# Attention scores' row maxima from fp32 rows in four row groups of TensorE, and a new order of the work on all engines

## The chip, the cores and the metric

The kernel runs on the 8 NeuronCores of one Trainium2 chip (two dies of four cores). Each core works on 2 of the 16 batch rows; the cores don't exchange anything. The metric is the device time of the slowest core in microseconds: 218.35 us as the median of 3 runs (217.46 to 218.42).

## The reference, cut to what matters

Two transformer layers on x [16, 256, 128], each an attention and a feed-forward part, with layer norms and modulation. The change is in the first one:

```python
# x: [B, L=256, D=128], H = 16 heads, dh = 8
h = layernorm(x) * (1 + ca) + sa
q, k, v = split(h @ Wqkv + bqkv, 3)                   # per head [L, 8]
content = einsum('bhid,bhjd->bhij', q, k)
rel = einsum('bhid,rd->bhir', q, rel_emb)             # rel = pad(rel, one column on the left)[..., :L]
scores = (content + rel) / sqrt(dh)
attn = softmax(scores, axis=-1)                       # row maximum taken out before exp
x = x + ga * ((attn @ v) @ Wout + bout)
# then: 16 experts, gated, weighted by the top 4 of a router; then layer 1: phases, cumulative sums over
# time ("memory") and Wo; then a gated mix of each token with the one before
```

## The kernel before, in words

All tiles of a core stay in SBUF. Activations stand transposed, features on the 128 partitions and the 256 tokens of one batch row in the free dimension; b = 0 and b = 1 are the two rows of a core. Each engine has a list of calls written out by hand (at the end of its block), and runs it strictly in that order; `need` and `wait_ge` put semaphore waits ahead of a call. Thus the order of each engine is a plain list in the program.

The first attention goes like this, for each row b. `head_1` to `head_6` transpose x, normalise it and make q and k (tile `qk`, fp32, partition 16 d + h for head h and component d; the relative term is added to k) and v (`vt`). For the scores, the kernel wants each head's 8 components on neighbouring partitions, and fp32 products at the price of bf16. So `qk` is cut into three bf16 parts (`part`, `rest`, `part_2`, `rest_2`; tile `qk_part`), and 18 DMAs copy the parts to partitions 32 to 103 of the tiles `q_rows`, `k_rows` (9 products of parts x 8 components; row 0's stand in the memory of `sc_all`, row 1's in `rows_1`). `heads_hot` writes 32 more partitions, which in the second pass take the row maximum out of the scores.

First pass: `scores(b, n)`, eight calls of four heads each, makes the scores of 128 tokens with all 256 in PSUM, 1024 columns a call, and VectorE's `maxima(b, n)` takes the maximum of each row. Row 0's calls use the two halves of `ring` in turn, row 1's the tile `side` alone, so that each call of row 1 waits for the maximum before it. `split_max`, `turn_max`, `copy_max` and `rows_of_max` turn the maxima and write them into `q_rows`. Second pass: `scores_t(b, n)` makes the transposed scores less maximum, ScalarE's `exps` the exponentials, and `values` multiplies them with v, four heads in four groups of 32 PSUM partitions. Row 1's first pass stands in between the calls of row 0's second pass. `turn_values`, `attn_norm`, `attn_out_1` and `attn_out_2` end the attention; `norm_mean`, `norm_variance`, `norm_deviation` are the layer norm behind it and `router` chooses experts.

After that come the experts (`gate_up`, `down_pair` on TensorE, `gate_clip`, `bend` on ScalarE, `expert_pair` on GpSimd, `up_first`, `last_first` on VectorE), with row 1's attention between those of row 0, then the second layer (`phases`, `phase_values`, `memory_wo` on TensorE, `memory_a` to `memory_s` on VectorE and `memory_in`, `memory_out` on GpSimd) and the last mix. `angles` are steps of VectorE that prepare the sines of fixed rotors (tile `rotors`, free until ScalarE writes it at 102.75 us); they only have to be done before that. `warm(n, bank)` are n matmuls of the identity whose result nobody reads, put where TensorE would stand idle.

DMAs from SBUF to SBUF are issued by SyncE (`spread`) and, for row 0's keys, by ScalarE (`spread_keys`); behind them in SyncE's queue stand the loads of the expert weights (`wgu`, `wdown`) and of `wo`, `wk`, `wv`.

## Time and profile before

| | us |
|---|---|
| median of 3 runs | 218.35 (217.46 to 218.42) |
| the profiled execution: its own time | 218.45 |
| its span, slowest core (core 3) | 216.7 |
| the other cores | 210.6 to 216.5 |
| busy: TensorE, VectorE, ScalarE, GpSimd | 175.7, 164.8, 120.0, 80.3 |
| row 0's first pass, from the first scores to the last maximum | 30.4 to 40.6 |
| row 0's second pass and row 1's first pass | 42.9 to 61.5 |
| row 1's second pass begins | 63.6 |
| experts begin | 79.2 |

The times of the last four lines are those of the span, on core 3. In the page PE is TensorE, PEld its weight loads, DVE is VectorE, ACT ScalarE, POOL GpSimd and SP SyncE; SPq and ACTq are the queues from which they issue DMAs. An fp32 matmul leaves two records in the trace, each with its weight load; a bf16 matmul leaves one. A record's duration holds the tail in which its results drain, which lies over the next one.

### The profile page before, as it was taken

What the parts mean: (1) busy time and instruction counts of PE and PEld (TensorE: products, weight loads), DVE (VectorE), ACT (ScalarE), POOL (GpSimd) and SP (SyncE); (2) the same over time, 40 slices, a digit from 0 to 9 for tenths busy, and PEclk for the clock granted to TensorE, in tenths of its full rate; (3) what the DMA queues carried; (4) which work ended last, traced back from release to release, by engine and by line L of the source; (5) the groups of instructions that cost most, each with busy time, mean ns of one, the idle gap of its engine ahead of it and who ended that gap; (6) DMA issues with size and microseconds to landing.
All of it is one profiled execution on the core that took longest, in us unless ns stands there. A gap on an engine that the chain in (4) does not pass through costs nothing.

```text
span 216.7 us, 2857 instructions; the slowest of 8 cores (210.6 to 216.7 us)
## 1 busy us (share of the span) xinstructions
PE 175.7 (81%) x950; PEld 136.1 (63%) x950; DVE 164.8 (76%) x315; ACT 120.0 (55%) x190; POOL 80.3 (37%) x73
## 2 busy tenths in 40 slices
PE   0289685889889999989999896595399966999892
PEld 0269472746655468887687775474378745888681
DVE  7766539745763988768985399999999999999231
ACT  3712179859236979579879979574245206250031
POOL 8101050000020002764037741807659965776010
PEclk9999999669996999999999999679569997699999
DMA  4802523598700000000000000000000000000000
GB/s 75 217 10 77 143 64 99 129 294 253 254 4 3 0 0 0 3 0 2 0 3 0 0 2 0 2 0 0 0 5 0 0 0 0 3 0 0 0 24 24
DMA packets 11887, 9.14 MB, mean 42 GB/s; under 512 B 1201, under 2 KB 10850, under 8 KB 11874
## 3 DMA queue, kind: packets, MB, share of 16 engines
q1 hardware_dynamic: 9984, 8.27, 13.6%
q10 hardware_dynamic: 1890, 0.70, 1.6%
q8 instruction: 7, 0.11, 0.2%
q14 instruction: 6, 0.05, 0.1%
HBM read 6.35 MB, written 0.26 MB: 31 GB/s over the span
## 4 chain that ended last, share of the span: by engine, by line
PE 52%; DVE 28%; issue 9%; ACT 5%; POOL 4%; DVEq 0%; POOLq 0%; ACTq 0%
PE ring L779 8%; PE pb L834 7%; PE pa L795 5%; DVE smax L1704 4%; PE ring L684 3%; DVE prod L1829 2%; PE pb L697 2%; PE pa L697 2%; POOL gsc L425 2%; PE side L809 2%; PE ring L735 2%; PE side L527 2%; PE side L655 2%; DVE ring L1848 2%; DVE pa L1848 2%
## 5 line engine op out<-in xcount | busy, mean ns | idle before, releaser
L779 PE MATMUL ring<-ht,wgu 128*128 128x256 f32 x128 | 30.6, 384 | 1.4 <-ACT upc L1258 1.0
L779 PEld LDWEIGHTS ring<-ht,wgu 128*128 128x128 f32 x128 | 24.4, 196 | 5.1 <-ACT gsc L1245 1.9
L834 PE MATMUL pb<-prod,wo 128*128 128x256 f32 x80 | 22.4, 428 | 0.3 <-POOL prod L442 0.3
L425 POOL TENSOR_TENSOR gsc<-gsc,rows 128x512 f32<-128x512 f32 x8 | 12.8, 1608 | 18.8 <-ACT gsc L1251 18.7
L834 PEld LDWEIGHTS pb<-prod,wo 128*128 128x128 f32 x80 | 17.0, 217 | 3.9 <-POOL prod L442 0.7
L398 POOL TENSOR_TENSOR rstd<-veps,mhalf 128x2 f32<-128x2 f32 x8 | 6.7, 838 | 31.4 <-DVE veps L1657 20.1
L442 POOL TENSOR_TENSOR prod<-prod,rotors 128x512 f32<-128x512 f32 x12 | 15.5, 1299 | 6.2 <-DVE prod L1842 4.8
L425 POOL TENSOR_TENSOR gsc<-gsc,sc_all 128x512 f32<-128x512 f32 x8 | 10.0, 1273 | 20.8 <-ACT gsc L1251 20.8
L795 PE MATMUL pa<-upc,wdown 128*128 128x256 f32 x64 | 17.7, 417 | 0.0
L434 POOL TENSOR_TENSOR prod<-o_raw,rotors 128x512 f32<-128x512 f32 x12 | 16.6, 1398 | 2.3 <-PE pb L834 1.9
L1245 ACT ACTIVATE gsc<-ring,gub_t 128x256 f32<-128x256 f32 x32 | 13.4, 473 | 4.8 <-PE ring L779 2.5
L809 PE MATMUL side<-hb,wk 128*128 128x256 f32 x32 | 10.7, 465 | 5.8 <-DVE frac L1805 4.3
L1704 DVE TENSOR_REDUCE smax<-side 128x4 f32<-128x1024 f32 x8 | 9.8, 1222 | 6.8 <-PE side L655 6.8
L1195 ACT ACTIVATE prob<-ring 128x1024 f32<-128x1024 f32 x12 | 11.9, 1021 | 4.8 <-PE ring L684 4.7
L795 PEld LDWEIGHTS pa<-upc,wdown 128*128 128x128 f32 x64 | 13.0, 208 | 2.4 <-DVE upc L1784 0.3
L1829 DVE TENSOR_TENSOR_SCAN prod<-keep,prod 128x512 f32<-128x512 f32 x8 | 11.6, 1471 | 1.4 <-POOL prod L434 1.4
L417 POOL TENSOR_TENSOR x<-xt,ya 128x256 f32<-128x256 f32 x2 | 1.5, 726 | 30.0 <-ACT ya L1215 30.0
L1784 DVE SCALAR_TENSOR_TENSOR upc<-upc,gsc 128x512 f32<-128x512 f32 x12 | 9.9, 826 | 3.4 <-POOL gsc L425 3.4
L809 PEld LDWEIGHTS side<-hb,wk 128*128 128x128 f32 x32 | 6.9, 231 | 8.3 <-DVE frac L1805 5.6
L1251 ACT ACTIVATE gsc<-gsc,gate_top 128x512 f32<-128x512 f32 x16 | 11.6, 727 | 0.2
L1151 ACT ACTIVATE hb<-centb 128x256 f32<-128x256 f32 x4 | 1.7, 419 | 18.2 <-DVE centb L1652 18.2
L1704 DVE TENSOR_REDUCE smax<-ring 128x4 f32<-128x1024 f32 x8 | 9.2, 1217 | 3.3 <-PE ring L655 3.3
(318 smaller groups left out, 436.6 us busy)
## 6 DMA issues: line engine op xcount, KB each, us to landing
wgu<-_L_ffn_gate_up_proj_dram SPq DMA_DIRECT2D x1, 2048.0 KB, 11.7
rows<-qk_part SPq DMA_DIRECT2D x18, 64.0 KB
upc<-in_L_wmod_dram SPq DMA_DIRECT2D x2, 384.0 KB, 6.0
sc_all<-qk_part SPq DMA_DIRECT2D x9, 64.0 KB
sc_all<-qk_part ACTq DMA_DIRECT2D x9, 64.0 KB
wo<-in_L_attn_Wo_dram SPq DMA_DIRECT2D x1, 512.0 KB, 12.9
wk<-in_L_attn_Wk_dram SPq DMA_DIRECT2D x1, 512.0 KB, 6.8
wv<-in_L_attn_Wv_dram SPq DMA_DIRECT2D x1, 512.0 KB, 8.0
```

The source lines that it names most:

```text
L425: pool.tensor_tensor(gsc[:, n % NG, :], gsc[:, n % NG, :], sca, ALU.mult).then_inc(S["gsc"], 1)
L434: pool.tensor_tensor(prods[g][:, n - 1, :], val[:, h, :], t[:, 2 * c:2 * c + 2, :].rearrange("p k t -> p (k t)"), ALU.mult).then_inc(S["in ...
L442: pool.tensor_tensor(prods[g][:, n - 1, :], prods[g][:, n - 1, :], t[:, 2 * c:2 * c + 2, :].rearrange("p k t -> p (k t)"), ALU.mult).then_ ...
L779: last = mm(ring[:, n % 2, g * 512 + j * L:g * 512 + (j + 1) * L], lhsT=wgu[:, 2 * n + j, g:2 * D:2], rhs=ht[:, b, :], start=True, stop=Tr ...
L795: last = mm(pa[:, 0:L], lhsT=wdown[:, 2 * n + j, :], rhs=upc[:, n % NU, j * L:(j + 1) * L], start=False, stop=(n == 7 and j == 1), skip_gr ...
L809: last = mm(pb_k[:, j * L:(j + 1) * L], lhsT=wk[:, (2 * c + j) * P:(2 * c + j + 1) * P], rhs=hb[:, b, 1:L + 1], start=True, stop=True, ski ...
L834: last = mm(pb[:, 0:L], lhsT=wo[:, (n - 1) // 2, 2 * c + j, :], rhs=prods[(b * CC + c) % 3][:, n - 1, j * L:(j + 1) * L], start=(c == 0 an ...
L1195: af(prob[:, n % NPT, :, :].rearrange("p i q -> p (i q)"), probability_bank(b, n), ACT.Exp).then_inc(S["prob"], 1)
L1245: af(gsc[:, n % NG, j * L:(j + 1) * L], ring[:, n % 2, j * L:(j + 1) * L], ACT.Relu, scale=-1.0, bias=gub_t[:, 0, 2 * n + j:2 * n + j + 1] ...
L1251: af(gsc[:, n % NG, :], gsc[:, n % NG, :], ACT.Silu, scale=-ALPHA, bias=gate_top[:, 0:1]).then_inc(S["silu"], 1)
L1704: nc.vector.tensor_reduce(smax[:, n // 4, 4 * (n % 4):4 * (n % 4) + 4], spread_bank(b, n).rearrange("p (h k) -> p h k", h=4), AX_X, ALU.ma ...
L1829: nc.vector.tensor_tensor_scan(prods[g][:, n - 1, :], keep[:, :], prods[g][:, n - 1, :], 0.0, ALU.mult, ALU.add).then_inc(S["cu" + str(n)], 1)
```

## The change

The first pass of both rows no longer uses the bf16 parts. Four DMAs a row (`spread_full`) copy the fp32 `qk` into `full_rows`, which lies in the memory of `rotors`: heads h with h % 4 = r go to the partitions 32 r to 32 r + 7, so that each of the four row groups of the array holds four heads with 8 components each. `scores_first` (row 0) makes the scores of four heads with four fp32 matmuls from two row groups in turn, each group writing one PSUM bank of `ring`. Row 1's pass is cut into 16 half calls (`scores_half`): two matmuls of one row group into one bank of `side`, and `maxima_half` reads that bank alone, so a half call waits for the maximum two half calls before it. The second pass is computed as before, from parts and rows; its 36 DMAs all stand on SyncE's queue now, behind the `spread_full` of their row, and `spread_keys` is gone. `heads_hot(0)` and the Exp table load change places on ScalarE. And the lists of TensorE, VectorE, ScalarE and GpSimd have a new order from start to end, with the same calls otherwise.

```diff
+            def spread_full(b):
+                need(sp, "q_sb", b, 1)
+                need(sp, "k_sb", b, 1)
+                for r in range(4):
+                    sp.dma_start(full_rows[32 * r:32 * r + DH, b, :, :, :].rearrange("p s n l -> p s (n l)"),
+                                 qk[r:P:4, b, :, :].rearrange("p n l -> p (n l)")).then_inc(SET["full" + str(b)], 16)
...
-            spread(0)
-            spread(1)
+            spread_full(0)
+            spread(0, 0)
+            spread(0, 1)
+            spread(0, 2)
+            spread_full(1)
+            spread(1, 0)
+            spread(1, 1)
+            spread(1, 2)
...
-            def scores(b, n):
+            def scores_half(n, i):
+                if n == 0 and i == 0:
+                    pe.wait_ge(SET["full1"], 16 * 4)
...
+                need(pe, "half_max", 0, 2 * n + i - 1)
+                for j in (2 * i, 2 * i + 1):
+                    r, s = heads_of(n % 4)[j]
+                    last = mm(side[:, j * L:(j + 1) * L], lhsT=full_rows[32 * r:32 * r + DH, 1, s, 0, (n // 4) * P:(n // 4 + 1) * P],
+                              rhs=full_rows[32 * r:32 * r + DH, 1, s, 1, :], start=True, stop=True, skip_group_check=True)
+                last.then_inc(S["half_ps"], 1)
+
+            def scores_first(b, n):
                 if n == 0:
-                    rows_landed(b)
-                    pe.wait_ge(*upto("act", "hot_" + str(b)))
+                    pe.wait_ge(SET["full" + str(b)], 16 * 4)
...
-                for j in range(4):
-                    h = 4 * (n % 4) + j
-                    last = mm(spread_bank(b, n)[:, j * L:(j + 1) * L], lhsT=q_rows[b][0:KR, h, (n // 4) * P:(n // 4 + 1) * P],
-                              rhs=k_rows[b][0:KR, h, :], start=True, stop=True, skip_group_check=True)
+                heads = heads_of(n % 4)
+                for j in (0, 2, 1, 3):
+                    r, s = heads[j]
+                    last = mm(spread_bank(b, n)[:, j * L:(j + 1) * L], lhsT=full_rows[32 * r:32 * r + DH, b, s, 0, (n // 4) * P:(n // 4 + 1) * P],
+                              rhs=full_rows[32 * r:32 * r + DH, b, s, 1, :], start=True, stop=True, skip_group_check=True)
...
+        def heads_of(u):
+            return [(r, 2 * (u // 2) + s) for r in (2 * (u % 2), 2 * (u % 2) + 1) for s in range(2)]
...
+            def maxima_half(n, i):
+                need(dve, "half_ps", 0, 2 * n + i + 1)
+                u = n % 4
+                top = smax[:, n // 4, :].rearrange("p (a c g r) -> p a g r c", a=2, c=2, g=2)
+                nc.vector.tensor_reduce(top[:, u // 2, u % 2, i, :], side[:, 2 * i * L:2 * (i + 1) * L].rearrange("p (c k) -> p c k", c=2),
+                                        AX_X, ALU.max).then_inc(S["half_max"], 1)
```

TensorE, the end of row 0's head and its first pass, before. L635 is `head_6`, L618 `head_3`, L627 `head_5`, L573 `turn_ffn`, L735 `warm`, L557 `turn_inv`, L655 `scores`, L665 `turn_max`:

```order
L635 MATMUL pa<-wqkv_v,hta 128x128 x2
L618 MATMUL pb<-ident,xn 128x128 x2
L627 MATMUL pb<-hta,wqk 128x256 x2
L573 MATMUL pa<-ident,gsc 128x128 x3
L735 MATMUL side<-ident 128x128 x7
L557 MATMUL pb<-ident,inv_c 128x128 x2
L655 MATMUL ring<-sc_all 128x256 x4
L635 MATMUL side<-wqkv_v,hta 128x128 x2
L655 MATMUL ring<-sc_all 128x256 x4
L735 MATMUL side<-ident 128x128 x4
L655 MATMUL ring<-sc_all 128x256 x24
L735 MATMUL side<-ident 128x128 x6
```

The same place now (L635 is `head_3`, L652 `head_6`, L644 `head_5`, L680 `scores_first`, L590 `turn_ffn`, L574 `turn_inv`, L761 `warm`, L690 `turn_max`):

```order
L635 MATMUL pb<-ident,xn 128x128 x2
L652 MATMUL pa<-wqkv_v,hta 128x128 x2
L644 MATMUL pb<-hta,wqk 128x256 x2
L652 MATMUL side<-wqkv_v,hta 128x128 x2
L680 MATMUL ring<-rotors 128x256 x8
L590 MATMUL pa<-ident,gsc 128x128 x3
L680 MATMUL ring<-rotors 128x256 x16
L574 MATMUL pb<-ident,inv_c 128x128 x2
L680 MATMUL ring<-rotors 128x256 x8
L761 MATMUL side<-ident 128x128 x11
L690 MATMUL ring<-identb,mpart 32x128 x2
```

The scores follow the head of row 1 directly; `turn_ffn` and `turn_inv` have moved behind the second and the sixth call, and the warm-ups behind the last.

TensorE, row 0's second pass with row 1's first pass in it, before (L684 is `scores_t`, L697 `values`, L707 `turn_values`):

```order
L655 MATMUL side<-rows_1 128x256 x4
L684 MATMUL ring<-sc_all 128x256 x12
L655 MATMUL side<-rows_1 128x256 x4
L697 MATMUL pa<-prob,vt 32x256 x8
L684 MATMUL ring<-sc_all 128x256 x8
L655 MATMUL side<-rows_1 128x256 x4
L697 MATMUL pa<-prob,vt 32x256 x8
L684 MATMUL ring<-sc_all 128x256 x4
L655 MATMUL side<-rows_1 128x256 x4
L684 MATMUL ring<-sc_all 128x256 x4
```

The same stretch now (L710 is `scores_t`, L665 `scores_half`, L723 `values`):

```order
L710 MATMUL ring<-sc_all 128x256 x4
L665 MATMUL side<-rotors 128x256 x4
L710 MATMUL ring<-sc_all 128x256 x8
L665 MATMUL side<-rotors 128x256 x4
L710 MATMUL ring<-sc_all 128x256 x4
L723 MATMUL pa<-prob,vt 32x256 x8
L710 MATMUL ring<-sc_all 128x256 x4
L665 MATMUL side<-rotors 128x256 x4
L723 MATMUL pa<-prob,vt 32x256 x8
L665 MATMUL side<-rotors 128x256 x2
L710 MATMUL ring<-sc_all 128x256 x8
L665 MATMUL side<-rotors 128x256 x4
```

Row 1's matmuls now stand in nine visits, seven of four matmuls (two half calls) and two of two; from `(3, 1), (4, 0)` on the two half calls of a visit belong to different calls.

VectorE in the same stretch, now (L1738 is `maxima_half`, L1622 `angles`, L1760 and L1764 `attn_norm`, L1745 and L1747 `split_max`):

```order
L1738 TENSOR_REDUCE smax<-side 128x2 x2
L1622 SCALAR_TENSOR_TENSOR prod<-prod 128x1024
L1738 TENSOR_REDUCE smax<-side 128x2 x4
L1622 SCALAR_TENSOR_TENSOR prod<-prod 128x1024
L1738 TENSOR_REDUCE smax<-side 128x2
L1622 SCALAR_TENSOR_TENSOR prod<-prod 128x1024
L1738 TENSOR_REDUCE smax<-side 128x2 x4
L1622 SCALAR_TENSOR_TENSOR prod<-prod 128x1024
L1738 TENSOR_REDUCE smax<-side 128x2 x2
L1760 RECIPROCAL rden<-ring 128x32
L1764 TENSOR_TENSOR o_tok<-ring,rden 128x128 x2
L1738 TENSOR_REDUCE smax<-side 128x2 x3
```

Four steps of `angles` stand between the half maxima; before, all six stood behind row 1's first pass.

## Rows read from the trace of the kernel before

**Rows 1.** The page, sections 1 and 2: busy time, and TensorE's clock in 40 slices.

```profile
PE 175.7 (81%) x950; PEld 136.1 (63%) x950; DVE 164.8 (76%) x315; ACT 120.0 (55%) x190; POOL 80.3 (37%) x73
...
PEclk9999999669996999999999999679569997699999
```

**Rows 2.** The page, section 4: the chain of waits that ended last, by engine.

```profile
PE 52%; DVE 28%; issue 9%; ACT 5%; POOL 4%; DVEq 0%; POOLq 0%; ACTq 0%
```

**Rows 3.** Timeline to 32: start, duration (us), engine, line, operation, tiles, [idle before, releaser].

```profile
16.10 0.42 DVE L1690 TENSOR_TENSOR qk<-ring,relb 128x256 f32<-128x256 f32 x1
...
17.27 6.72 SPq L338 DMA_DIRECT2D sc_all<-qk_part  x9
...
17.48 2.56 PE L527 MATMUL side<-c_t,upc 128*128 128x2 f32 x12
...
20.30 1.22 PE L635 MATMUL pa<-wqkv_v,hta 128*128 128x128 f32 x4
...
24.25 2.08 PE L627 MATMUL pb<-hta,wqk 128*128 128x256 f32 x4 [0.74 <-ACT hta L1170]
...
26.75 2.27 PE L735 MATMUL side<-ident 128*128 128x128 f32 x14
...
29.09 0.69 POOL L393 TENSOR_TENSOR inv_c<-t_col,mhalf 128x2 f32<-128x2 f32 x1
...
30.38 0.60 PE L655 MATMUL ring<-sc_all 104*128 104x256 bf16 x4
```

**Rows 4.** Timeline, 30 to 54: row 0's first pass and the begin of its second.

```profile
31.02 8.01 DVE L1704 TENSOR_REDUCE smax<-ring 128x4 f32<-128x1024 f32 x7 [3.32 <-PE ring L655]
...
31.71 1.06 PE L735 MATMUL side<-ident 128*128 128x128 f32 x8
...
39.07 0.61 SPq L341 DMA_DIRECT2D rows<-qk_part  x1
39.34 1.22 DVE L1704 TENSOR_REDUCE smax<-ring 128x4 f32<-128x1024 f32 x1
...
41.36 0.36 PE L665 MATMUL ring<-identb,mpart 128*32 128x128 bf16 x2
...
42.17 0.35 PEld L655 LDWEIGHTS side<-rows 104*128 104x128 bf16 x4 [0.68 <-DMA rows<-qk_part]
...
42.91 1.03 PE L684 MATMUL ring<-sc_all 104*128 104x256 bf16 x8
```

**Rows 5.** Windows: stretch, length, busy time by engine, granted clock, DMA share, GB/s.

```profile
42.90:63.50 20.60, 18.56 (x160) 11.57 (x160) 12.88 (x18) 10.58 (x14) 0.72 (x1) 0.92 0.71 217
...
45.00:48.20 3.20, 3.20 (x24) 1.27 (x23) 1.23 (x1) 1.51 (x2) 0.00 (x0) 0.50 1.00 307
...
66.00:69.00 3.00, 3.00 (x23) 1.15 (x22) 1.56 (x2) 1.64 (x3) 0.00 (x0) 0.52 0.02 5
79.20:119.90 40.70, 39.14 (x192) 32.10 (x191) 30.66 (x81) 33.46 (x58) 18.26 (x15) 1.00 0.00 1
125.00:198.70 73.70, 58.89 (x231) 47.71 (x230) 72.73 (x93) 33.36 (x62) 45.23 (x35) 0.84 0.00 1
```

**Rows 6.** Timeline of TensorE: `values` about 49.7, its first records alone, and `gate_up`.

```profile
49.67 0.42 PE L697 MATMUL pa<-prob,vt 128*32 128x256 f32 x4
...
49.67 0.16 PEld L697 LDWEIGHTS pa<-prob,vt 128*32 128x32 f32 x8 [0.21 <-issue]
49.67 1.07 PE L697 MATMUL pa<-prob,vt 128*32 128x256 f32 x16
...
88.33 3.62 PE L779 MATMUL ring<-ht,wgu 128*128 128x256 f32 x16
```

**Rows 7.** VectorE: groups by shape (busy, mean ns), and its timeline about 106.

```profile
L1704 DVE TENSOR_REDUCE smax<-side 128x4 f32<-128x1024 f32 x8 | 9.8, 1222 | 6.8 <-PE side L655 6.8
...
106.07 3.22 DVE L1616 TENSOR_SCALAR wo<-wo,cols 128x128 f32<-128x128 f32 x16
...
109.81 0.48 DVE L1797 SCALAR_TENSOR_TENSOR x<-pa,mods,x 128x256 f32<-128x256 f32 x1
```

More of the change, by code:

```diff
@@ L888, in _ @@
             turn_bias()
+            head_3(1)
             head_6(0)
-            head_3(1)
             head_5(1)
+            head_6(1)
+            scores_first(0, 0)
+            scores_first(0, 1)
             turn_ffn()
+            scores_first(0, 2)
+            scores_first(0, 3)
+            scores_first(0, 4)
+            scores_first(0, 5)
+            turn_inv()
+            scores_first(0, 6)
+            scores_first(0, 7)
             warm(7, pb_k)
-            turn_inv()
-            scores(0, 0)
@@ L896, in _ @@
[L896 to L897 removed]
             warm(4, pb_k)
[L899 to L904 removed]
+            turn_max(0)
             warm(6, pb_k)
[L906 to L907 removed]
             scores_t(0, 0)
+            scores_half(0, 0)
+            scores_half(0, 1)
             scores_t(0, 1)
             scores_t(0, 2)
[L911 removed]
+            scores_half(1, 0)
@@ L923, in _ @@
             scores_t(0, 7)
-            scores(1, 4)
-            values(0, 5)
+            scores_half(4, 1)
+            scores_half(5, 0)
             values(0, 6)
             values(0, 7)
-            scores(1, 5)
+            scores_half(5, 1)
+            scores_half(6, 0)
             turn_values(0)
+            scores_half(6, 1)
+            scores_half(7, 0)
             warm(4, spare)
-            scores(1, 6)
             attn_out_1(0)
+            scores_half(7, 1)
             attn_out_2(0)
-            scores(1, 7)
+            turn_max(1)
@@ L1019, in _ @@
             norm_mean(1, "3")
-            warm(3, ring[:, 0, 512:1024])
             phase_values(0, 3)
@@ L1930, in _ @@
             maxima(0, 5)
+            mix_weights()
             maxima(0, 6)
+            maxima(0, 7)
+            inverse_roots()
+            split_max(0)
             head_6(1)
-            maxima(0, 7)
-            split_max(0)
             rows_of_max(0)
-            maxima(1, 0)
-            maxima(1, 1)
-            maxima(1, 2)
-            inverse_roots()
-            maxima(1, 3)
-            maxima(1, 4)
-            maxima(1, 5)
+            maxima_half(0, 0)
+            maxima_half(0, 1)
+            angles(1, 0)
+            maxima_half(1, 0)
+            maxima_half(1, 1)
+            maxima_half(2, 0)
+            maxima_half(2, 1)
+            angles(1, 1)
+            maxima_half(3, 0)
+            angles(2, 0)
+            maxima_half(3, 1)
+            maxima_half(4, 0)
+            maxima_half(4, 1)
+            maxima_half(5, 0)
+            angles(2, 1)
+            maxima_half(5, 1)
+            maxima_half(6, 0)
             attn_norm(0)
-            maxima(1, 6)
-            maxima(1, 7)
+            maxima_half(6, 1)
+            maxima_half(7, 0)
+            maxima_half(7, 1)
             split_max(1)
+            rows_of_max(1)
             centre(0, "2")
-            rows_of_max(1)
+            angles(3, 0)
             epsilon(0, "2")
             scale(0, "2")
-            angles(1, 0)
+            angles(3, 1)
             route(0)
             route_2(0)
-            angles(1, 1)
-            angles(2, 0)
-            angles(2, 1)
-            angles(3, 0)
-            angles(3, 1)
             angles_clip(0)
+            angles_clip(1)
+            angles_abs()
+            up_first(0, 0)
             attn_norm(1)
-            angles_clip(1)
-            up_first(0, 0)
-            angles_abs()
             up_first(0, 1)
```

392 lines of the change are left out of this document (188 added, 204 removed).

## The prediction, made before the changed kernel ran

> **What bounds the kernel now.** The busy lines and the granted clock come first [rows 1]: TensorE is busy 81% of the span and VectorE 76%, so no single engine is the bound all through. The chain that ended last [rows 2] is TensorE for 52% and VectorE for 28%. The reader is then to walk the timeline of the first 43 us, because the change starts there. Row 0's q and k stand in `qk` at 16.10 + 0.42 = 16.52, but its first scores matmul begins at 30.38 [rows 3]. In between lie the three bf16 parts, nine copies from SyncE's queue (17.27 to 23.99), nine from ScalarE's, and then `turn_inv`, which TensorE holds ahead of the scores and which waits for GpSimd's 29.09 + 0.69. The eight maxima of row 0 then run on VectorE without a gap: seven in 8.01 us, the eighth ends at 40.56, and the second pass starts at 42.91 [rows 4]. From there to the second pass of row 1, 42.9 to 63.5, TensorE is busy 18.56 of 20.60 us, and 3.20 us of that run at half the clock (granted 0.50) [rows 5]. From 79.2 to 119.9 it is busy 39.14 of 40.70: the expert stage is TensorE's. After 125 VectorE is (72.73 of 73.70 us). So an earlier start helps only as far as TensorE's added work, up to 119.9, leaves of it.
>
> **The head.** The span is 216.7 us and the profiled execution took 218.45, 0.1 above the median of the three runs; the sum is made against 218.45. Row 0's first pass no longer needs parts or maxima of GpSimd: it needs four copies of `qk`. SyncE issued nine in 6.72 us, 0.75 each [rows 3], so four are out at 16.52 + 3.0 = 19.5, and with some 2 us to land (an estimate from row 1's copies: the last issue ended at 39.68, and TensorE waited for it until 42.17 [rows 4]) they are there by 22. That is not the last thing: TensorE now has `head_3(1)`, `head_6(0)`, `head_5(1)` and `head_6(1)` ahead. The modulations end at 20.04; with bias, transposes and `head_6(0)` (1.22) this is 22.0, ScalarE's `hta` adds 0.65, `head_5(1)` 2.08, `head_6(1)` half of 1.22 more [rows 3]: 25.4. The first call of four fp32 matmuls: 0.43 each at the full clock (eight in 3.62 with a tail of 0.17 [rows 6]), twice that at half pace. Two row groups write two PSUM banks, so two run together: 0.86 + 0.17 or 1.72 + 0.17. `head_5(1)` took 2.08 for two, half pace, and the warm-up matmuls from 26.75 on turned to the full pace in their middle, so I take the slow one for the first call only: maxima start at 27.3, not 31.02, 3.7 earlier. Then a half of the ring is used in turn by VectorE (8.01/7 = 1.14) and by TensorE (1.03 and two hand-overs of about 0.1), 2.4 for two calls, 1.2 a call; 8 x 1.2 = 9.6, plus `mix_weights` 0.7 of which half hides. Before it was 9.5. The last maximum ends at 37.2; `inverse_roots` (0.41) and the split (0.40) follow, 38.0. TensorE has eleven warm-ups between its last scores and `turn_max`, 0.27 each (four in 1.06 [rows 4]), 2.9 us after about 35.7: 38.6. So `turn_max` is at 38.6 instead of 41.36 and the second pass 2.7 us earlier, at 40.2. **Head: -2.7.** What would be late next: the copies of the spread. All 18 now go through SyncE behind the four: 22 x 0.65 to 0.75 from 16.52 is 30.8 to 33, landed by 36, 4 us ahead of use. Queued behind on SyncE are 22 copies for row 1 (the first four, needed at 40.6, out by 34 to 36; the rest by 45 to 50, needed at 62), then the expert weights, which before followed row 1's last copy at 39.7 and now go out up to 10 us later, needed at 79. ScalarE loses its nine issues and gets the 3.6 us `heads_hot(0)` instead, idle time both.
>
> **Row 1's first pass.** Removed: eight calls of four bf16 matmuls, 0.43 each back to back (0.60 with the tail, row at 30.38 [rows 3]), 3.4 us. Added: 32 fp32 matmuls in nine visits, seven of a pair of half calls and two of one half. A half is two matmuls of one row group, 0.86. A pair takes 0.86 if the two groups overlap at once, 1.29 if only neighbours in program order do, 1.72 if not at all. No row of before has two row groups; the nearest is `values`, column groups: eight fp32 matmuls in 1.07 where one after another would be 3.45, four records starting within 0.04 us [rows 6]. I take 0.90 for a pair, near that row: 7 x 0.9 + 1.7 = 8.0, so +4.6, with +4.3 and +10.3 as ends (7.7 or 13.8, less 3.4). Each visit also changes between the full array and row groups: in before the weight loader idles 0.21 us ahead of `values`, about 0.1 of it lost [rows 6]; 14 more changes are +1.4 (0 to 2.9). The Trainium skill ("TensorEngine Tiling (Array Packing)", Key Properties) says that changing the tiling mode drains TensorE; the trace shows such a gap of 0.21. By a full drain of 0.21 at each it would be +2.9. VectorE's 16 half maxima (eight full ones took 9.8 [rows 7]; half as long plus overhead, 10.6) and four of the `angles` (1024 fp32 columns each like a full maximum, so 1.2 each, 4.9) fit beside 20 us of TensorE.
> **Sum for row 1's pass: +6.0**, between +4.3 and +13.2.
>
> **What pays it back.** The denser TensorE should not fall to half pace at 45 to 48.2: 3.20 at granted 0.50 is 1.6 us of work lost [rows 5], -1.6 (0 if it falls again). Idle time of TensorE in that stretch, 20.60 - 18.56 = 2.0, is filled: -1.8 (0 to -2.0). The fall at 66 to 69 (0.52, 1.4 lost) may stay, as TensorE still waits for the row of maxima there: half, -0.7. Four of the six `angles` are gone from 66 to 79, which brings `up_first` ahead of a VectorE backlog, and 1.56 us of idle time in 79.2 to 119.9 can go: -0.9 (0 to -1.5). Steps that only change places later (GpSimd's, the memory stage) I cost at nothing: VectorE does the same work there, in one unbroken row, and it hides them.
> Total: -2.7 + 6.0 - 1.6 - 1.8 - 0.7 - 0.9 = **-1.7**, 218.45 - 1.7 = 216.75. Against the median I say **216.8**.
>
> **Rivals.** (a) No change: the pair overlaps only between neighbours, 1.29. That is 7 x 0.4 = +2.8; about 1 us of it falls into waits that the forecast counts as filled otherwise: 218.5. For it: the two halves of a pair stand in the order r, r, r', r', not alternating as in row 0's pass. Against: the records of `values` also stand two by two and still start by fours. (b) Slower: bank by bank, a pair does not overlap at all, 1.72, since the second matmul of a half waits for its own row group and the other bank's half waits for its maximum. +5.7, less 1 for waits: 221.5. It decides from a pair of about 1.5 on; then the stretch from the second pass of row 0 to that of row 1 grows from 20.6 to some 27 us. (c) Row groups do not overlap at all, in row 0's pass either: 4 x 0.43 = 1.72 a call instead of 1.2 is +4.2 in the head on top of (b): 225.7. The page "TensorE: Matmul & The Clock Gate" of the Trainium skill, Part 3, speaks against (c): it gives 3.07 times for four row groups; no row here shows it. (d) The late order loses: `memory_weights` (3.22 for the weights and some 0.7 more) stood ahead of `experts_out(0)`, which ran at 109.81 [rows 7]. It now stands between `centre(0, "3")` and `epsilon(0, "3")`: the mean is 2.5 us earlier, the variance waits up to 3.9. If the phases of row 0 start 1.5 to 3 us later than the rest allows, the memory stage of VectorE moves with them: 219.6. The other way round it is a gain of the same kind.
>
> **Numbers.** Half a per cent, 1.1 us, is what a measurement of this kernel can tell from no change: 217.26 to 219.44. Forecast 0.40, and 0.03 for (d) turned round: faster 0.43. (a) 0.27: same. (b) 0.18, (c) 0.05, (d) 0.07: slower 0.30. The low end takes every bound at its good side: pair 0.86, half-pace stretches gone (-3.0), head -3.5, idle filled, no drain: 213.8. The high end reaches (b) with its waits, 221.8; (c) is left out. The forecast's own range, which also holds (a), is 215.2 to 218.8.
>
> **What the profile of the changed kernel would show.** Right: first fp32 scores at about 25.5, first maximum at 27.3 and one each 1.2 us; `turn_max(0)` near 38.6 and the second pass near 40.2; pairs of half calls in 0.9 to 1.1 us including the tail; no granted clock of 0.5 between 40 and 50; row 1's second pass near 64 and the first `gate_up` near 78. Wrong: maxima 1.7 us apart (row groups in turn); pairs of 1.7 us; a wait on the copies of `rotors` or `sc_all`; the half pace staying through row 0's first pass, which would make each of its calls 1.9 us and the head 2 us later than before; or a `phases(0, 0)` later than 119.9 in spite of an earlier `gate_up`.

## The result, and the profile after

The changed kernel takes 235.20 us as the median of 4 runs (234.99 to 235.39); the kernel before, run beside it, takes 218.38 us (217.46 to 220.01). The ratio is 1.076, with a 95% interval of 1.066 to 1.086: 16.8 us slower, where 1.6 us faster was forecast, and outside the range given. The profiled execution took 235.12 us, its span on the slowest core (core 6) 233.0 us. Some executions of a kernel fall into a slower state of the chip; in the sets of experiments below, a single number in brackets behind a median is the median without them.

The page of the changed kernel: busy time, TensorE's clock in 40 slices, and two groups of section 5 (to be read beside [rows 1] and [rows 7]).

```profile
PE 195.8 (84%) x1014; PEld 147.2 (63%) x1014; DVE 166.2 (71%) x323; ACT 120.3 (52%) x190; POOL 80.8 (35%) x73
...
PEclk9999999977555599999999999999959999979999
...
L1738 DVE TENSOR_REDUCE smax<-side 128x2 f32<-128x512 f32 x16 | 10.4, 687 | 15.9 <-PE side L665 15.9
...
L665 PE MATMUL side<-rotors 8*128 8x256 f32 x64 | 15.4, 552 | 0.0
```

TensorE is busy 20.1 us longer, the other engines as long as before. In the first half of the clock row stand two slices of 7 and four of 5, where before there were three slices of 6. VectorE waits 15.9 us for the half calls of row 1 (L665), while TensorE has no idle time before them: TensorE became the bound there.

Where the 16.7 us between the two profiled executions (218.45 and 235.12) went, by the starts of the stages on the slowest core of each. The times of before are those of core 3, those of after of core 6.

| stage begins | before | forecast | after | after less before, of the stage that ended |
|---|---|---|---|---|
| first scores of row 0 | 30.4 | 25.4 | 25.4 | -5.0 |
| second pass of row 0 | 42.9 | 40.2 | 44.4 | +6.5 |
| second pass of row 1 | 63.6 | 64 | 79.2 | +14.1 |
| experts (`gate_up`) | 79.2 | 78 | 95.4 | +0.6 |
| `phases(0, 0)` | 119.9 | not after 119.9 | 136.1 | 0 |
| last mix, its last call begins | 213.7 | | 230.0 | +0.1 |

All of the loss is there before the experts begin. The head, first: the changed kernel's timeline of core 6 from the first scores on (L680 `scores_first`, L1730 its maxima, L690 `turn_max`, L710 `scores_t`), columns as in [rows 3].

```profile
25.39 2.10 PE L680 MATMUL ring<-rotors 8*128 8x256 f32 x16
...
27.52 2.36 DVE L1730 TENSOR_REDUCE smax<-ring 128x4 f32<-128x1024 f32 x2 [1.59 <-PE ring L680]
28.80 3.21 PE L680 MATMUL ring<-rotors 8*128 8x256 f32 x16 [0.47 <-DVE smax L1730]
30.92 2.36 DVE L1730 TENSOR_REDUCE smax<-ring 128x4 f32<-128x1024 f32 x2 [1.04 <-PE ring L680]
32.20 3.21 PE L680 MATMUL ring<-rotors 8*128 8x256 f32 x16 [0.20 <-DVE smax L1730]
...
36.49 2.32 PE L680 MATMUL ring<-rotors 8*128 8x256 f32 x16
...
42.72 0.28 PE L690 MATMUL ring<-identb,mpart 128*32 128x128 bf16 x2
...
44.37 0.60 PE L710 MATMUL ring<-sc_all 104*128 104x256 bf16 x4
```

A line holds two calls (16 records, eight matmuls). The first two need not wait and lie in different row groups, so they overlap; the later pairs take 3.21 us with the tail, about 1.7 a call without waits, twice the forecast's 0.86. VectorE gets its maxima two by two with 1.04 us of waiting between, so that two calls take 3.4 us instead of 2.4. That is core 6, and cores 3 and 5 look the same. On the other five cores the first two calls are shorter, as the clock rose during them, but it fell again before 30. On core 0 (the records of the first two calls, then two windows: length, busy time of PE, PEld, DVE, ACT, POOL, granted clock):

```profile
25.39 1.58 PE L680 MATMUL ring<-rotors 8*128 8x256 f32 x16
...
28.00:31.00 3.00, 2.71 (x18) 1.92 (x20) 2.60 (x3) 3.00 (x8) 1.52 (x2) 0.79 0.42 111
31.00:43.00 12.00, 12.00 (x61) 9.44 (x60) 7.57 (x12) 4.58 (x4) 0.00 (x0) 0.50 0.46 98
```

Then row 1's pass, between row 0's second pass and `values` (L723); the half calls are L665. TensorE of core 6:

```profile
44.91 1.14 PE L665 MATMUL side<-rotors 8*128 8x256 f32 x8
45.98 1.05 PE L710 MATMUL ring<-sc_all 104*128 104x256 bf16 x8
...
53.15 1.07 PE L723 MATMUL pa<-prob,vt 128*32 128x256 f32 x16
...
57.03 2.08 PE L665 MATMUL side<-rotors 8*128 8x256 f32 x8
59.04 1.94 PE L723 MATMUL pa<-prob,vt 128*32 128x256 f32 x16
...
69.67 2.08 PE L665 MATMUL side<-rotors 8*128 8x256 f32 x8
71.68 2.08 PE L761 MATMUL ring<-ident 128*128 128x128 f32 x8
```

A pair of half calls is 8 records: 1.14 us with its tail at first, 2.08 later; the sixteen records of `values`, which the change doesn't touch, go from 1.07 to 1.94 with it. From about 55 on everything on TensorE runs at half pace, and no line here has an idle time before it. The windows of that core (length, busy time of PE, PEld, DVE, ACT, POOL, then the granted clock) say the same:

```profile
44.40:79.20 34.80, 34.73 (x190) 20.26 (x188) 17.25 (x28) 13.88 (x14) 0.73 (x1) 0.61 0.48 144
79.20:95.40 16.20, 15.59 (x135) 9.02 (x134) 9.96 (x26) 13.13 (x17) 0.70 (x1) 0.90 0.01 2
95.40:136.10 40.70, 39.78 (x200) 33.37 (x200) 28.32 (x80) 34.67 (x59) 19.70 (x15) 1.00 0.00 1
```

TensorE is busy 34.73 of 34.80 us and is granted 0.61 on average. The other cores begin the second pass of row 1 at 71.1 to 75.9; all of them are granted 0.50 to 0.56 between 65 and 75. The time is that of the slowest core, so it pays for the longest of these holes.

### The profile page after: what moved, and what is told of

It reads as the page before. It is cut to its first block and busy times, and to the rows that moved or that the text cites. A ratio compares the mean times of both kernels' runs of the same rounds, so it can differ in the third digit from the quotient of the medians.

```text
span 233.0 us, 3003 instructions; the slowest of 8 cores (222.1 to 233.0 us)
## 1 busy us (share of the span) xinstructions
PE 195.8 (84%) x1014; PEld 147.2 (63%) x1014; DVE 166.2 (71%) x323; ACT 120.3 (52%) x190; POOL 80.8 (35%) x73
## 5 line engine op out<-in xcount | busy, mean ns | idle before, releaser
L860 PE MATMUL pb<-prod,wo 128*128 128x256 f32 x80 | 20.8, 408 | 2.0 <-DVE prod L1907 1.3
L1738 DVE TENSOR_REDUCE smax<-side 128x2 f32<-128x512 f32 x16 | 10.4, 687 | 15.9 <-PE side L665 15.9
L459 POOL TENSOR_TENSOR prod<-prod,rotors 128x512 f32<-128x512 f32 x12 | 15.9, 1334 | 13.8 <-DVE prod L1876 9.2
L860 PEld LDWEIGHTS pb<-prod,wo 128*128 128x128 f32 x80 | 16.0, 204 | 5.2 <-DVE prod L1907 1.1
L442 POOL TENSOR_TENSOR gsc<-gsc,rows 128x512 f32<-128x512 f32 x8 | 11.6, 1449 | 21.3 <-ACT rows L1264 11.0
L821 PE MATMUL pa<-upc,wdown 128*128 128x256 f32 x64 | 15.8, 384 | 1.6 <-DVE upc L1825 1.6
L665 PE MATMUL side<-rotors 8*128 8x256 f32 x64 | 15.4, 552 | 0.0
L1811 DVE TENSOR_SCALAR upc<-ring,up_b 128x256 f32<-128x256 f32 x24 | 10.4, 476 | 6.9 <-PE ring L805 6.9
L821 PEld LDWEIGHTS pa<-upc,wdown 128*128 128x128 f32 x64 | 11.8, 190 | 4.2 <-DVE upc L1825 2.4
L415 POOL TENSOR_TENSOR rstd<-veps,mhalf 128x2 f32<-128x2 f32 x8 | 7.2, 906 | 20.6 <-DVE veps L1681 11.4
L1730 DVE TENSOR_REDUCE smax<-ring 128x4 f32<-128x1024 f32 x8 | 9.4, 1221 | 5.1 <-PE ring L680 5.1
L835 PE MATMUL side<-hb,wk 128*128 128x256 f32 x32 | 9.1, 408 | 4.4 <-DVE frac L1839 4.4
L665 PEld LDWEIGHTS side<-rotors 8*128 8x128 f32 x64 | 9.1, 260 | 4.4 <-issue 1.9
```

The source lines that it names most:

```text
L442: pool.tensor_tensor(gsc[:, n % NG, :], gsc[:, n % NG, :], sca, ALU.mult).then_inc(S["gsc"], 1)
L459: pool.tensor_tensor(prods[g][:, n - 1, :], prods[g][:, n - 1, :], t[:, 2 * c:2 * c + 2, :].rearrange("p k t -> p (k t)"), ALU.mult).then_ ...
L665: last = mm(side[:, j * L:(j + 1) * L], lhsT=full_rows[32 * r:32 * r + DH, 1, s, 0, (n // 4) * P:(n // 4 + 1) * P], rhs=full_rows[32 * r:3 ...
L821: last = mm(pa[:, 0:L], lhsT=wdown[:, 2 * n + j, :], rhs=upc[:, n % NU, j * L:(j + 1) * L], start=False, stop=(n == 7 and j == 1), skip_gr ...
L860: last = mm(pb[:, 0:L], lhsT=wo[:, (n - 1) // 2, 2 * c + j, :], rhs=prods[(b * CC + c) % 3][:, n - 1, j * L:(j + 1) * L], start=(c == 0 an ...
L1738: nc.vector.tensor_reduce(top[:, u // 2, u % 2, i, :], side[:, 2 * i * L:2 * (i + 1) * L].rearrange("p (c k) -> p c k", c=2), AX_X, ALU.ma ...
```

## The experiments

The theory after this reading, A: TensorE's clock falls, and stays down, because the new matmuls reach only 8 partitions of each row group; that TensorE is busy doesn't help. Its rivals, B: TensorE's short waits for the maxima are the reason. C: the bank-by-bank calls cost what they cost at any clock. D: the late order.

Kernels of one set ran on one chip; the first and the third set ran on the same one. The kernel before took 220.0 us in the first set, 223.5 (223.4) in the second, 223.1 (221.4) in the third and 223.0 (222.3) in the last, while the changed kernel took 235.2 and 234.5 (235.2) in two sets. So the ratios are compared inside a set, and the stage times of the traces across sets. "Median core" is the median over the 8 cores of the profiled execution.

### First set: 32 partitions, row 1 on bf16, warm-ups, and TensorE alone

e1_k32 fills `rotors` with zeros first (GpSimd) and lets the matmuls read all 32 partitions of a row group; the sums get only zeros added.

```diff
+                pool.memset(rotors[:, :, :, :].rearrange("p b k l -> p (b k l)"), 0.0).then_inc(*mark("pool", "full_z"))
...
-  lhsT=full_rows[32 * r:32 * r + DH, 1, s, 0, ...], rhs=full_rows[32 * r:32 * r + DH, 1, s, 1, :]
+  lhsT=full_rows[32 * r:32 * r + 32, 1, s, 0, ...], rhs=full_rows[32 * r:32 * r + 32, 1, s, 1, :]
```

> The changed kernel, but each head's operands take the whole strip of 32 partitions (8 of data, 24 zeroed by one GpSimd memset ahead of the copies), so the matmuls have the same columns, the same number and the same order. Theory A (the clock falls because the matmuls of the first passes reach only 8 partitions of each row group): the half pace between the second pass of row 0 (44) and that of row 1 (79) goes, this stretch shrinks from 35 to some 24 us, total about 220 to 224. Theory B (what costs is TensorE's added work and the waits bank by bank, the clock follows from the waits): nothing changes, 234 to 236. Theory C (the new order of the lists does it): nothing changes either.

Measured: 226.86 us in two runs, above the 220 to 224 expected; ratio 1.032 (1.012 to 1.052). The granted clock is 1.00 on all eight cores in each stretch from 44.4 to 85, and the second pass of row 1 comes 23.9 us after that of row 0 (26.4 on the median core of the changed kernel, 34.8 on core 6). Only the number of partitions was changed in these matmuls, and the hole is gone: this speaks for A and against B. C keeps a part, as 23.9 is not 20. The zeros themselves cost: a memset of 3.51 us on GpSimd at 2.01, and the first scores start at 28.8 instead of 25.4.

e2_row1_bf16 gives row 1's 16 half calls the bf16 rows of before, with everything else (bank by bank, new order) as in the changed kernel; `spread_full(1)` is left out.

```diff
-  lhsT=full_rows[32 * r:32 * r + DH, 1, s, 0, ...], rhs=full_rows[32 * r:32 * r + DH, 1, s, 1, :]
+  lhsT=q_rows[1][0:KR, 4 * s + r, ...], rhs=k_rows[1][0:KR, 4 * s + r, :]
```

> The changed kernel, but row 1's sixteen half calls read the bf16 rows (104 partitions) as the kernel before did, in the same places of the same order, with the same waits bank by bank; its four fp32 copies are gone, and heads_hot(1) stands ahead of copy_max(0). Row 0's first pass stays fp32. Theory A and the plain work of TensorE both expect the stretch 44 to 79 to fall back to about 20 to 22 us and the total to 219 to 222, with what is left over the kernel before (1.5 us) from row 0's first pass. Theory C (order): stays above 230. Theory B' (the waits bank by bank): stays above 228.

Measured: 222.6 us in two runs, ratio 1.013 (0.994 to 1.032). The stretch is 18.6 us on the median core and the clock is 1.00 in it. The kernel before takes 19.1 us on its cores 0, 4 and 5, whose clock holds through the stretch as well. So bank by bank and the new order cost nothing there by themselves; the fp32 operands of row 1 are the whole of the stretch's loss. The head is as late as in the changed kernel (second pass of row 0 at 44.7).

e3_warm puts two full-array warm-up matmuls behind each of the seven pairs of half calls.

```diff
+            warm(2, pb)
```

> The changed kernel with two matmuls of the identity over the full array after each of the seven pairs of half calls (14 in all, 3.7 us at the full clock). Plain work: 3.7 us slower at the full clock, up to 7 at the half clock, 239 to 242. Theory A: the full-array matmuls may keep the clock up; then the stretch shrinks by up to 12 us less the 3.7 they cost, total 226 to 232.

Measured: 230.1 us, ratio 1.047 (1.033 to 1.061). With 8 partitions the clock is 1.00 on all eight cores up to 65, and on cores 0, 3, 4 and 6 on to 85; on the other four it falls at about 71, as the stretch ends (0.83 to 0.84 from 65 to 75). The cores' second passes of row 1 begin at 71.0 to 72.3, where those of the changed kernel spread from 71.1 to 79.2. Work of the full array between the calls of 8 partitions holds the clock through the stretch here; each pair of them costs 0.71 us with its tail, and the stretch is 26.6 us on nearly every core.

e4_micro is TensorE alone, all else left out: 32 full-array matmuls, then 160 fp32 matmuls of 256 columns in four row groups with 8 partitions each, with 32 each, then 160 in four column groups, with full-array matmuls in between, and at the end mixes with bf16.

> Not the computation: it measures TensorE alone, on all 8 cores, without a wait between the matmuls, 256 columns each, in stretches one after another: 32 fp32 over the full array; 160 fp32 of 8 partitions in four row groups; 32 full; 160 of 32 partitions in four row groups; 32 full; 160 fp32 in four column groups; 32 full; eight times (8 bf16 of 104 partitions, 4 fp32 of 8 partitions in four row groups, 8 fp32 in column groups); 32 full; the same mix with 32 partitions; 32 full; 80 bf16; 8 full. Theory A: the granted clock falls to 0.5 during the 8-partition stretch although nothing waits (160 take 17 us at the full clock and 34 at half), and in the first mix, and not, or less, in those of 32 partitions. Theory B: it stays at 1.0 (or at one lower level everywhere), since TensorE never waits.

Its timeline of TensorE (L62 row groups, L67 column groups), and windows of the three stretches with the granted clock:

```profile
21.33 30.03 PE L62 MATMUL ps<-a 8*128 8x256 f32 x320
...
67.95 17.55 PE L62 MATMUL ps<-a 32*128 32x256 f32 x320
...
99.44 17.47 PE L67 MATMUL ps<-a 128*32 128x256 f32 x320
...
21.33:51.30 29.97, 29.97 (x322) 26.04 (x321) 0.00 (x0) 0.00 (x0) 0.58 0.01 2
67.95:85.50 17.55, 17.55 (x322) 16.39 (x321) 0.00 (x0) 0.00 (x0) 1.00 0.01 3
```

The same 160 matmuls, back to back and waiting for nobody: 30.03 us at a granted 0.58 with 8 partitions (28.7 to 30.1 on the eight cores), 17.55 us at 1.00 with 32 (on all). This settles it for A against B, as far as the fall goes: there is no idle time in the slow stretch. The two mixes, in which bf16 matmuls of 104 partitions and column groups stand between the row groups of 8, stayed at 1.00 here.

### Second set: the late order, and the head

e5_oldlate is e2_row1_bf16 with the last part of the four lists (82 calls of TensorE, 72 of ScalarE, 101 of VectorE, 43 of GpSimd) in the order of before. One of its places, on GpSimd:

```diff
-            memory_in(0, 1, 1)
+            memory_in(0, 1, 2)
```

> As the run with row 1's half calls on bf16 rows, and besides that the last part of the lists of TensorE (82 calls), ScalarE (72), VectorE (101) and GpSimd (43), from row 1's fourth gate_up on, stands in the order of the kernel before. If the new late order costs what the first four runs let one suspect (1.7 to 2 us from the first gate_up to the end, on the median core), this run is 1.5 us faster than that one and level with the kernel before or 0.5 above. If the difference is only scatter of cores, it stays at +1.2%.

e6_k32 is the changed kernel with 32 partitions for both rows, and ScalarE, idle there, writes the zeros.

```diff
+            def zero_full():
+                act.wait_ge(*upto("pool", "ident"))
+                af(rotors[:, :, :, :].rearrange("p b k l -> p (b k l)"), ident[:, 0:1].to_broadcast([P, 2 * CT * L]),
+                   ACT.Copy, scale=0.0).then_inc(*mark("act", "full_z"))
```

> The changed kernel with operands of 32 partitions in both rows' first passes, the zeros now written by ScalarE in idle time (the first try wrote them with GpSimd, which held up VectorE and began the scores at 28.8 instead of 25.4). Theory A: first scores at 25.4, clock full from 44 on, row 1's second pass at 66 to 67 instead of 71.9, total 3.5 us below the first try: 222 to 224. Theory B: 234 to 236.

e7_best32 is e5_oldlate with 32 partitions for row 0 in the same way.

> As e5 (row 1 on bf16 rows, old late order), and row 0's fp32 operands take 32 partitions with zeros from ScalarE. If the half pace of row 0's first pass comes from the 8 partitions, it rises to the full pace at about 29 and the second pass starts at 41.5 to 42.5 instead of 44.7: 216 to 217.5, below the kernel before. If it comes from the waits between the calls, the second pass stays at 44.5 and the time with e5.

e8_warm_head is e5_oldlate with two full-array warm-ups behind each of row 0's calls 2 to 7 (8 partitions).

```diff
             scores_first(0, 1)
+            warm(2, pb[:, 256:512])
```

> As e5, with two matmuls of the identity over the full array after each of row 0's calls 1 to 6; the operands stay at 8 partitions. If it is the kind of matmul that holds the pace down, the twelve full ones (0.27 each at the full pace) lift it in part: second pass at 42.5 to 44. If waits do it, they lift it as well, since they fill TensorE's idle time; if neither, the second pass is up to 3 us later than in e5.

| | ratio to before | second pass of row 0 | of row 1 | `gate_up` |
|---|---|---|---|---|
| e5_oldlate | 0.992 (0.989 to 0.996) | 44.7 | 63.3 | 78.2 |
| e6_k32 | 1.000 (0.995 to 1.004) | 42.4 | 66.3 | 81.2 |
| e7_best32 | 0.997 (0.993 to 1.001) | 42.4 | 64.3 | 79.2 |
| e8_warm_head | 1.034 (1.028 to 1.040) | 52.9 | 71.5 | 86.4 |

(The stage times are those of the median core.) With 32 partitions the stretch is 23.9 us at full clock, so row 1's fp32 pass costs about 5 us over bf16 (18.6) even when the clock holds. The first scores start at 25.4 in all four, and the second pass of row 0 comes 2.3 us earlier with 32 partitions than with 8. e7_best32 gives that gain back, and its time missed what was expected: from 42.4 to 64.3 is 21.9 us, against 18.6 in e5_oldlate, because five cores fall to half pace at some time between 43 and 50. On core 4:

```profile
47.00:50.00 3.00, 3.00 (x20) 1.76 (x21) 2.26 (x3) 1.77 (x2) 0.00 (x0) 0.50 1.01 311
```

From 25 to 65 no matmul of this kernel reads fewer than 32 partitions, and the kernel before, where that holds too, falls at 45 to 48.2 [rows 5]. So few partitions are one cause of a fall and not the only one; theory A explains the long hole of the changed kernel, not these falls of 3 to 7 us.

e8_warm_head missed. TensorE stood less idle, but from 30 on at the latest it was at half pace on all cores to about 50 (on four of them the clock had risen at about 26 and fallen again before 30), and the warm-ups, 1.22 us a time at that pace, only queued ahead of the calls:

```profile
29.38 2.08 PE L683 MATMUL ring<-rotors 8*128 8x256 f32 x8
31.39 1.22 PE L764 MATMUL pb<-ident 128*128 128x128 f32 x4
32.54 2.08 PE L683 MATMUL ring<-rotors 8*128 8x256 f32 x8
```

So filling TensorE's waits does not bring the clock back when it has to rise, though e3_warm had shown that it keeps it from falling.

### Third set: all on one chip

The changed kernel again (r9_after), e6_k32 as r10_k32, e2_row1_bf16 as r11_row1_bf16 and e5_oldlate as r12_oldlate, with the edits shown above.

> The changed kernel again, on the same chip as the next three, since the kernel before differed between chips (218.4, 220.0 and 223.5 us). Expected 1.065 to 1.08 times the kernel before.

> The changed kernel with 32-partition operands again. Theory A: 10 to 15 us below the changed kernel on the same chip, 1.00 to 1.01 times the kernel before.

> Row 1's half calls on bf16 rows again: 0.99 to 1.01 times the kernel before; the difference to the run before it is the plain work of row 1's fp32 pass at the full clock, 3 to 4 us, less the 2.3 us that row 0's pass loses at half pace.

> The same with the old late order, against it on the same chip. If the new late order costs 1.5 to 2 us, the ratio to the kernel before is 0.007 to 0.009 lower than that of the run before it; if it costs nothing, they agree within their intervals.

| | us, median | ratio to before | from row 0's second pass to row 1's |
|---|---|---|---|
| before | 223.08 (221.39) | | |
| r9_after | 234.45 (235.20) | 1.051 (1.062), from the medians | 23.9 to 35.0, by core |
| r10_k32 | 224.75 (222.76) | 1.009 (0.996 to 1.022) | 23.9 |
| r11_row1_bf16 | 221.27 | 0.990 (0.984 to 0.995) | 19.3 |
| r12_oldlate | 220.26 | 0.987 (0.983 to 0.991) | 18.6 |

32 partitions instead of 8, nothing else but the zeros, take 9.7 us off the changed kernel by the first medians and 12.4 by those in brackets. They bring it level with the kernel before, not below it. The ratio of r9_after is a little under what was expected. The cleanest view is inside one execution of it. On core 0 its clock held, on core 6 it fell; on r10_k32 it held on all eight. First r9_after, core 0 and core 6, in the stretch from row 0's second pass to row 1's:

```profile
45.80:69.80 24.00, 23.20 (x191) 14.93 (x191) 16.48 (x28) 13.88 (x14) 0.73 (x1) 1.00 0.71 203
...
44.30:79.20 34.90, 34.82 (x191) 20.32 (x191) 17.34 (x28) 13.88 (x14) 0.72 (x1) 0.61 0.50 143
```

and the same stretch of r10_k32, core 0:

```profile
42.40:66.30 23.90, 23.11 (x190) 14.85 (x188) 16.71 (x28) 13.88 (x14) 0.72 (x1) 1.00 0.73 218
```

The same 191 matmul records take 23.20 us at 1.00 and 34.82 at 0.61. With 8 partitions and a held clock the stretch is as long as with 32. The few partitions thus cost nothing themselves; they cost the clock, and not on every core: in the two profiled executions of the changed kernel it fell in this stretch on 14 cores of 16, and in the three with 32 partitions in both rows (e1_k32, e6_k32, r10_k32) on none of 24.

r12_oldlate has the lowest median of the set: row 0's first pass from fp32 rows, row 1's from bf16 rows bank by bank, the old order late. By its ratio it is 1.3% faster than before here and was 0.8% faster as e5_oldlate. But the ratios of the last two lines stand against the 223.08 of the kernel before; against its 221.39 they are 0.999 and 0.995. The gain is a small one, between 0.5% and 1.3%. The ratio of one kernel differs between sets too: e2_row1_bf16's was 1.013, from two runs, in the first and is 0.990 here. The late order alone is worth about 1.0 us at most (221.27 to 220.26, and the two intervals overlap).

### Fourth set: why half pace stays through the head

> TensorE alone, the rest of the computation left out. Six stretches, each after a pause of about 14 us that VectorE makes, so that each may start at half pace: 160 fp32 matmuls of 256 columns in four row groups with 8 partitions each, the same with 16, the same with 32, 32 over all 128 partitions, a mix of two full-array matmuls of 128 columns to four of 8 partitions, and 96 of bf16. Theory A (too few partitions are reached): the stretch of 8 stays at or falls to a granted 0.5 and takes near 30 us, that of 32 comes to 1.00 and takes 18 to 20 us; the one of 16 lies between, and which way it goes is not forecast; the mix comes to 1.00. Theory B (pauses alone keep the pace down): all stretches lift to 1.00 at the same distance from their start, and 8, 16 and 32 partitions take the same 18 to 20 us.

e13_micro2, TensorE's timeline on the slowest core; each stretch but the first begins after a pause of about 11 us; the first begins at 6.16, as the program starts. L73 are row groups, L63 the full array, L83 the full-array part of the mix.

```profile
6.16 34.52 PE L73 MATMUL ps<-a 8*128 8x256 f32 x320 [6.16 <-DVE h L45]
...
52.80 34.52 PE L73 MATMUL ps<-a 16*128 16x256 f32 x320 [10.98 <-DVE w L51]
...
99.52 20.36 PE L73 MATMUL ps<-a 32*128 32x256 f32 x320 [11.05 <-DVE w L51]
...
131.56 18.80 PE L63 MATMUL ps<-a 128*128 128x256 f32 x66 [11.05 <-DVE w L51]
161.40 1.23 PE L83 MATMUL ps<-a 128*128 128x128 f32 x4 [11.05 <-DVE w L51]
162.55 1.24 PE L73 MATMUL ps<-a 8*128 8x256 f32 x8
```

160 matmuls at full clock are 17.55 us (e4_micro). From half pace, 8 and 16 partitions take 34.52 us on all eight cores, half pace to the end; 32 partitions take 19.1 to 20.4, so they go to full pace within the stretch. The mix of two full-array matmuls to four of 8 partitions repeats its two lines to its end at 217, at half pace on all cores, though half of its time is the full array. Where 16 lies had been left open; here it goes with 8. The pause is the same ahead of 16 and of 32 partitions, so B falls for the rise as well. The kernel's first pass of row 0 is such a stretch where it starts at half pace and the work of the full array ahead of it has not brought the clock up.

e14_k32_warm is e7_best32 with one full-array warm-up behind each of row 0's calls 3 to 6.

> Row 0's operands of 32 partitions (as e7_best32), and one full-array fp32 matmul of 256 columns after each of row 0's calls 3 to 6, where TensorE waits for the maxima; row 1 on bf16. Theory A (partitions reached): the pace was lifted by 32 partitions already, so row 0's second pass starts as in e7_best32, 42 to 43 us, and the ratio to before is within 1% of e7_best32's. Theory B (the idle time holds the pace down): the fuller TensorE goes to full pace earlier, so the calls of row 0 come at 1.2 us each and its second pass starts at 40 to 41 us. Theory C (added matmuls only queue ahead of the calls, as in e8_warm_head): the second pass starts 1 to 4 us later than 42.4.

Measured: 221.85 us, ratio 0.997 (0.994 to 1.001), as e7_best32's. Its second pass of row 0 starts at 45.4 on the median core, later than 42.4, so the first theory's number missed. The cores part: on three the calls take 1.13 us and the second pass starts at 40.3 to 41.1; on five they take 2.08 for most of the pass and it starts at 45.3 to 47.3, and three of these five (cores 3, 4 and 7) had begun with a call of 1.13 at 28.7 to 28.8, so that they rose and fell again. Core 0 and core 1 (L683 the scores, L764 the warm-ups):

```profile
29.55 1.13 PE L683 MATMUL ring<-rotors 32*128 32x256 f32 x8
30.61 0.49 PE L764 MATMUL pb<-ident 128*128 128x128 f32 x2
...
31.52 2.08 PE L683 MATMUL ring<-rotors 32*128 32x256 f32 x8
33.53 0.80 PE L764 MATMUL pb<-ident 128*128 128x128 f32 x2
```

With 32 partitions, then, the clock can rise in the head and stay up, but it doesn't do so on every core (here on three). With 8 it stayed up on none: in the changed kernel it rose on five cores, at about 26, and fell again before 30. In all seven profiled executions of full kernels with 8 partitions and without added warm-ups in the head (56 cores) row 0's second pass starts at 44.3 to 45.8; in the three with 32 partitions from the same start and without warm-ups (e6_k32, e7_best32, r10_k32; 24 cores) at 40.1 to 43.7. What decides on which core it rises is not settled, and this run leaves a share in it to something other than the partitions.

## Why the prediction was wrong, point by point

- **First scores at 25.4: right** (25.39), and so were the copies: TensorE waits neither for `rotors` nor for `sc_all` in the changed kernel.
- **"I take the slow one for the first call only" failed.** This is the first step that was wrong. The warm-ups at 26.75 had gone to full pace in their middle [rows 3], and I carried that over to matmuls of another kind. Row groups of 8 partitions don't bring the clock up (e13_micro2: 34.52 us at half pace to the end): on core 6 all eight calls ran at half pace, a pair in 3.4 us instead of 2.4. On five other cores the clock rose in the first two calls, as I had expected, but from 31 to 43 it was granted 0.50 (core 0). The partitions are not the whole of it: with 32 the second pass of row 0 starts at 42.4 on the median core, still not at 40.2, and in e6_k32 and r10_k32 the clock fell back in the head on every core. The second pass of row 0 started at 44.4 (median core 44.7) instead of 40.2. "The half pace staying through row 0's first pass" was listed among the signs of being wrong, at 2 us later than before; it was 1.5 to 1.9. It should have had a chance and a price of its own, in the sum.
- **A pair of half calls in 0.90: right at the full clock.** 1.14 us with its tail; the next matmul starts 1.07 after it. The two row groups overlap, and rivals (a), (b) and (c) didn't come. At half pace it is 2.08 with its tail, and the next starts 2.01 after it; this looks like (b)'s 1.72, and is another thing: `values`, unchanged, doubled with it.
- **+6.0 for row 1's pass and the stretch of 23 us: right at the full clock.** 20.6 + 6.0 - 1.6 - 1.8 = 23.2 was the forecast; the core that kept its clock took 24.0, and the kernel with 32 partitions 23.9. The work is nearly as forecast: the kernel before on its core 4, whose clock held, is busy 16.93 us in 19.00 (below), r9_after on its core 0 23.20 in 24.00, so +6.3; of the idle time 1.3 us were filled where the forecast had 1.8.

```profile
42.90:61.90 19.00, 16.93 (x161) 11.10 (x161) 12.85 (x18) 10.46 (x14) 0.73 (x1) 1.00 0.76 228
```

- **"The denser TensorE should not fall to half pace" failed, and made most of the loss.** It is the term of -1.6 in the pay-back. Its bound was "0 if it falls again"; on core 6 a mean of 0.61 over 34.8 us is about 27 us at half pace, and the fall cost 2.4 us on the median core (26.4 against 24.0) and 10.8 on the slowest (34.8), which sets the time. I read the clock as something that idle time lowers and dense work holds. The page "TensorE: Matmul & The Clock Gate" of the Trainium skill, Part 1, has the gate follow how busy the engine has been. The traces show that being busy is not enough: TensorE was busy 34.73 of 34.80 us at 0.61 here, and 29.97 of 29.97 at 0.58 in e4_micro.
- **-0.7 and -0.9 for the stages behind: not there.** From row 1's second pass to the experts it took 16.2 us instead of 15.6, at a clock of 0.90, as the half pace reached into it. With the clock held it is 14.9 (r9_after's core 0), 0.7 less than before, the number of the forecast but not its reason: the kernel before takes 14.0 on its cores 4 and 5, which don't fall there, so the fall went whole and 0.9 us came in its place, from what isn't shown. The experts took 40.7 as before; `angles` filled no idle time that was worth anything.
- **The late order at nothing: right**, within 1 us. From `phases(0, 0)` to the last mix 93.9 us against 93.8, and r12_oldlate against r11_row1_bf16 differs by 1.0. Rival (d) did not come.

The sum, against 218.45: the head +1.5 instead of -2.7; the stretch +14.1, of which about +3.3 is the fp32 work, less the fall that the kernel before has there itself (24.0 less 20.7; against a core of before whose clock held, 19.1, it is +4.9), and +10.8 the clock; +0.6 behind; +0.1 late; that is 16.3 in the span, and 16.7 in the time.

## What to carry to other kernels

A matmul that reads few partitions is not only a matmul that wastes rows: row groups of 8 partitions did not hold TensorE's clock (30.03 us for what takes 17.55), those of 8 or 16 did not raise it (34.52), and in the kernel everything beside them went to half pace, on most cores and not on all. Where rows are packed into row groups, pad them with zeros to 32 partitions, which here cost one memory fill of 3.6 us on an idle engine and no TensorE time (and 3.4 us of the start where the fill stood on GpSimd, which was not idle), and take the clock row of every core as a check of such a change, not the busy share. When a forecast has a term "the clock stays up", price its failure at half pace over the whole stretch on the slowest core, and don't take as evidence what another kind of matmul did in the same place.

## What was not expected of the hardware

- 160 fp32 matmuls of 256 columns in four row groups: 30.03 us with 8 partitions and 17.55 with 32, the difference being the granted clock alone (0.58 against 1.00).
- From half pace 8 and 16 partitions never rose (34.52 us on all cores), 32 did (19.1 to 20.4); full-array matmuls in between kept the clock from falling in e3_warm, but did not bring it back in e8_warm_head between 30 and 50, nor raise it in e13_micro2's mix, where they were half of the time.
- The granted clock of a window is not the pace before the clock's first change in a trace. It reads 1.00 over the 34.52 us stretches, whose matmuls take twice their time at full pace, and over the head (25.4 to 44.4) of the changed kernel on core 6. There the durations have to be read. The windows of e13_micro2's first two stretches, and of that head:

```profile
6.00:41.00 35.00, 34.84 (x321) 30.61 (x322) 0.01 (x1) 0.00 (x0) 1.00 0.00 1
52.00:88.00 36.00, 35.20 (x322) 28.47 (x322) 0.71 (x2) 0.00 (x0) 1.00 0.01 1
```

```profile
25.40:44.40 19.00, 18.34 (x109) 13.98 (x109) 12.46 (x20) 9.29 (x14) 2.95 (x3) 1.00 0.43 101
```

- Two row groups of 8 partitions, two matmuls each, overlap: 1.14 us with the tail for four matmuls, where one alone takes 0.43. Four row groups of 32 partitions overlap as well as four column groups do: 17.55 and 17.47 us for 160.
- Cores of one execution (r9_after) differ by 11.1 us in one stretch (23.9 and 35.0) with the same instructions. The two that kept their clock are the ones that came to it last, at 45.8; the two that lost most came first, at 44.3 and 44.5. Whether that is the cause is not shown.

Left open: what decides on which cores the clock falls or rises, what makes it fall for some microseconds in stretches without matmuls of few partitions, and why the kernel before takes 218.4 us in one set and 223 in another while the changed one takes about 235 in both; the chip alone it is not, as one chip gave 220.0 and 223.1.
